# Second attention of a two-layer block: a step's jobs reordered into runs, and its PSUM copies shared anew between two engines

**Profile.** The page is one execution under the profiler, slowest core; times in us unless marked ns, Lnnn a source line. Parts: engine busy times, 40 slices in busy tenths (PEclk is TensorE's granted clock), DMA queues, the critical chain, the costliest instruction groups (busy, mean ns, idle before and its releaser), DMA issues. The chain is left out here.

```text
span 688.8 us, 15435 instructions; the slowest of 8 cores (685.3 to 688.8 us)
## 1 busy us (share of the span) xinstructions
PE 630.8 (92%) x5582; PEld 356.9 (52%) x5582; DVE 479.1 (70%) x1131; ACT 435.6 (63%) x1255; POOL 293.0 (43%) x437
## 2 busy tenths in 40 slices
PE   5689999999999797699999999999999999998777
PEld 3433323442222453366666666666766666766635
DVE  3479999888888554577766676767576767776356
ACT  2489999899999654555555555555455555555224
POOL 2002224134546100464546454646566676653104
PEclk9999999999999999899999999999999999999989
DMA  6226840000000001000000001000000000000000
GB/s 105 84 62 143 224 97 2 1 3 1 1 1 1 2 1 35 1 1 2 1 2 1 1 2 32 1 2 1 2 1 2 21 16 6 2 2 1 1 1 16
DMA packets 25729, 15.21 MB, mean 22 GB/s; under 512 B 14387, under 2 KB 23477, under 8 KB 25526
## 3 DMA queue, kind: packets, MB, share of 16 engines
q1 hardware_dynamic: 25654, 14.22, 8.7%
HBM read 10.67 MB, written 0.26 MB: 16 GB/s over the span
## 5 line engine op out<-in xcount | busy, mean ns | idle before, releaser
L791 ACT ACTIVATE a_e<-a_score,a_neg_max 128x256 f32<-128x256 f32 (+1 forms) x416 | 189.0, 614 | 17.0 <-DVE a_neg_max L886 16.9
L1690 DVE TENSOR_SCALAR_CACHE_REDUCE a_e<-a_score,mask_fill 128x577 f32<-128x577 f32 (+1 forms) x128 | 131.8, 1048 | 89.9 <-PE a_score L1453 89.9
L1635 POOL TENSOR_SCALAR a_e<-a_e,a_recip 128x1601 f32<-128x1601 f32 x64 | 102.5, 1608 | 150.3 <-DVE a_recip L1702 150.3
L886 DVE TENSOR_REDUCE a_neg_max<-a_score 128x2 f32<-128x512 f32 (+1 forms) x208 | 136.8, 682 | 34.5 <-PE a_score L688 33.5
L1543 ACT ACTIVATE a_e<-a_e,a_least 128x1601 f32<-128x1601 f32 x64 | 103.9, 1626 | 73.6 <-DVE a_least L1697 73.6
L791 ACT ACTIVATION_READ_ACCUMULATOR a_e<-a_score,a_neg_max 128x1 f32 (+1 forms) x416 | 130.9, 348 | 0.0
L1431 PE MATMUL a_bank<-ident,a_e 128*128 128x128 f32 (+1 forms) x832 | 117.5, 281 | 8.2 <-POOL a_e L1635 6.9
L1470 PE MATMUL a_out_acc<-a_eT,v 128*64 128x128 f32 (+1 forms) x1664 | 118.3, 280 | 0.0
L1431 PEld LDWEIGHTS a_bank<-ident,a_e 128*128 128x128 f32 (+1 forms) x832 | 92.0, 142 | 38.0 <-issue 25.2
L1470 PEld LDWEIGHTS a_out_acc<-a_eT,v 128*64 128x64 f32 (+1 forms) x1664 | 88.3, 136 | 27.7 <-issue 24.8
L1536 ACT ACTIVATE a_eT<-a_bank 128x512 f32<-128x512 f32 (+1 forms) x128 | 58.0, 514 | 57.0 <-PE a_bank L1431 57.0
(11 more groups left out here) (219 smaller groups left out, 655.7 us busy)
## 6 DMA issues: line engine op xcount, KB each, us to landing
a_k_op<-a_k_parts SPq DMA_DIRECT2D x28, 100.1 KB, 2.2
a_mask_i<-in_mask_BxSxS_ik SPq DMA_DIRECT2D x2, 1089.0 KB, 10.9
a_mask_i<-in_mask_BxSxS_ik SPq DMA_DIRECT2D x2, 512.0 KB, 7.8
a_ctx_rows<-in_ctx SPq DMA_DIRECT2D x2, 512.0 KB
a_wkv_in<-in_L_xattn_Wkv SPq DMA_DIRECT2D x1, 1024.0 KB
a_ctx_rows<-in_ctx SPq DMA_DIRECT2D x2, 256.0 KB, 4.9
a_wq_in<-in_L_xattn_Wq SPq DMA_DIRECT2D x1, 512.0 KB
a_w_e_in<-in_L_ffn_ew SPq DMA_DIRECT2D x1, 512.0 KB
```

The source lines that it names most:

```text
L791: ex = nc.scalar.activation(e[n % SLOTS][0:r, i, :], score[w % SCORES][0:r, i % 2, :], ACT.Exp, bias=neg_max[n % SLOTS][0:r, i:i + 1], acc ...
L886: nc.vector.tensor_reduce(neg_max[n % SLOTS][0:r, w % 2 * 2:w % 2 * 2 + 2], score[w % SCORES][0:r, :, :], AX.X, ALU.max, negate=True).then ...
L1635: nc.gpsimd.tensor_scalar(x, x, recip[u % SLOTS][:, 0:1], 1.0, ALU.mult, ALU.mult).then_inc(s_norm, 1)
L1690: nc.vector.tensor_scalar(e[u % SLOTS][:, w], taken(i, half), sh.mask_fill[:, b * QT + q:b * QT + q + 1], None, ALU.add, ALU.min, accum_ou ...
```

**Timings so far.**

| what | value |
|---|---|
| time, median of 3 (693.07 to 716.02) | 693.44 us |
| time of the profiled execution | 690.63 us |
| its span on the slowest core (685.3 to 688.8 over the cores) | 688.8 us |
| TensorE matmuls, busy | 630.8 us, 92% |
| VectorE busy | 479.1 us, 70% |
| ScalarE busy | 435.6 us, 63% |
| GpSimd busy | 293.0 us, 43% |
| scores of the second attention, first to last matmul issued | 269.8 to 628.7 us |

**Reference program.**

```python
def _L1_xattn_ref(x, context, mask, Wq, Wkv, Wout, bout):
    kv = context @ Wkv                      # context: (b, 1601, 128), Wkv: (128, 2 * 1024)
    k, v = jnp.split(kv, 2, axis=-1)
    q = x @ Wq                              # x: (b, 256, 128), layer-normed
    q, k, v = (_split_heads(q), _split_heads(k), _split_heads(v))
    dots = jnp.einsum('bhnd,bhmd->bhnm', q, k) * SCALE
    dots = dots - (1.0 - mask.astype(jnp.float32))[:, None, :, None] * MASK_NEG
    attn = jax.nn.softmax(dots, axis=-1)
    out = jnp.einsum('bhnm,bhmd->bhnd', attn, v)
    ...
    return out @ Wout + bout
```

**Modification.** TensorE's order within a step becomes: first score half, value, key and query projections, second score half, all value products, all transposes of the first head, all of the second. The copies of projected keys out of PSUM move from VectorE to ScalarE. Of the turned weights ScalarE copied all four banks of the first head and VectorE all of the second; now VectorE copies the four of the first head and the first of the second, ScalarE the remaining three. GpSimd splits a step's keys ahead of that step's normalisations, and VectorE forms the first head's reciprocal after its first copy of a step instead of after the third of the second head. The arithmetic is unchanged.

```diff
@@ step(s)
-        if s == 0:
-            return [*half[0], *k[:2], *v, *half[1], *k[2:], *other]
         end = [("project", 0, HP - 1)] if s == UNITS else []
-        return [*half[0], *first[:2], *v[:1], *first[2:], *v[1:], *pv[:4], *half[1], *pv[4:9], *second[:2], *pv[9:11],
-                *second[2:], *k[:1], *pv[11:], *k[1:], *other, *end]
+        return [*half[0], *v, *k, *other, *half[1], *pv, *first, *second, *end]
...
     def emptier(j):
-        if j[0] == "v" or (j[0] == "t" and j[2] == 0):
+        if j[0] in "vk" or (j[0] == "t" and j[2] and j[3]):
             return "act"
         return "dve"
...
@@ pv(d, t), TensorE
-                    wait_emptied(pe, ("t", d, 0, NC - 1))
+                    wait_emptied(pe, ("t", d, 1, 0))
                     wait_emptied(pe, ("t", d, 1, NC - 1))
...
@@ ScalarE
+            def copy_k(j):
+                m, r = k_jobs.index(j), CH[j[3]][1]
+                act.wait_ge(s_filled, jobs.filled(j))
+                if m >= 2:
+
+                    act.wait_ge(s_k, m - 1)
+                nc.scalar.activation(k_in[m % 2][:, 0:r], bank[jobs.bank(j)][:, 0:r], ACT.Copy,
+                                     scale=1.0 / W_SCALE).then_inc(s_emptied["act"], 1)
...
-                    elif j[0] == "t" and j[2] == 0:
+                    elif j[0] == "k":
+                        copy_k(j)
+                    elif j[0] == "t" and emptier(j) == "act":
                         copy_turned(j)
...
@@ GpSimd
-            for j in steps[0]:
-                if j[0] == "k":
-                    split_k(j)
             for s in range(UNITS):
+                for j in steps[s]:
+                    if j[0] == "k":
+                        split_k(j)
                 for u in (2 * s, 2 * s + 1):
                     pool.wait_ge(s_rec, u + 1)
                     ...
-                for j in steps[s] if s else []:
-                    if j[0] == "k":
-                        split_k(j)
...
@@ VectorE
-                elif j[0] == "k":
-                    m, r = k_jobs.index(j), CH[j[3]][1]
-                    if m >= 2:
-
-                        dve.wait_ge(s_k, m - 1)
-                    nc.vector.tensor_scalar(k_in[m % 2][:, 0:r], bk_[:, 0:r], 1.0 / W_SCALE, None,
-                                            ALU.mult).then_inc(s_emptied["dve"], 1)
...
-                    if j[0] == "t" and j[2] == 1 and j[3] == 2 and s < UNITS:
+                    if j[0] == "t" and j[2:] == (0, 0) and s < UNITS:
                         reciprocal(2 * s)
```

More of the change, by code:

```diff
@@ L1717, in _ @@
                                 least_of(s, i)
-                    elif j[0] in "tkqy" and emptier(j) == "dve":
+                    elif j[0] in "tqy" and emptier(j) == "dve":
                         empty(j)
-                    if j[0] == "t" and j[2] == 1 and j[3] == 2 and s < UNITS:
+                    if j[0] == "t" and j[2:] == (0, 0) and s < UNITS:
                         reciprocal(2 * s)
```

**Estimate beforehand.** TensorE was taken as the bound, over 31 steps of 11.4 us. Per step, -1.15 us of pauses, +0.5 for the takes and +1.15 for the banks gave +0.5, 15 us in all: 708 us, range 695 to 719.

**Effect.** Slower: a run takes 3.2% more time than it did.

The changed kernel takes 715.35 us (median of 4 runs, 715.16 to 729.06) against 693.26 us of the kernel before: slower, by a ratio of 1.0323 (95% interval 1.0299 to 1.0346). Some executions of either kernel fall in a slower state, at a lower granted clock (729.06 us here, 716.02 before); the medians hold them, the ratios and intervals leave them out. The profiled execution took 715.51 us, its span is 713.7 us on the slowest core. Busy time hardly moved: TensorE's matmuls 625.3 us (88% of the span) for 630.8, VectorE 467.8, ScalarE 445.2. What grew is the time in which TensorE waits.

The account below looks back on a forecast made before the run.

Parts of the forecast that it names:

- its direction: Whole kernel: slower by over 2% at chance 0.55, within 2% at 0.37, faster by over 2% at 0.08.
- The wait between the halves: Second score half waits for VectorE's takes: 2.65 us to fill, projections fill about 2.1, about +0.5 us a step.
- the last steps only named as worse: Last steps have no projections to fill the wait between score halves: more than +0.5 us a step, no size given.
- The run of transposes against three banks: 26 transposes in one run outpace VectorE's copies out of three banks: 3.95 us in place of 2.8, +1.15 a step.
- The pauses called issue: TensorE's pauses at borders between transposes, value products and fp16 work: 1.5 us a step, about 1.15 of it saved.
- The faster case that the prediction weighed: Copies on both engines overlap, ring costs only 0.4 us, projections cover the takes: step 10.75 us, time about 673 us.
- the first step and the end roughly cancel: End gains as value products cover a GpSimd wait; first step has four key jobs before its second half; roughly cancelling.
- the key copies' move to ScalarE: Key copies out of PSUM on ScalarE: claimed to change nothing on TensorE's chain.

**Why the prediction was right in its direction, and where its terms were off.**

Forecast were 708 us in a range of 695 to 719, slower; measured were 715.35 us. **The main cause is the one that was forecast: with all value products and transposes behind the second score half, TensorE has too little work while VectorE takes the first half out of PSUM, and waits for it.** With 6 of the 13 tiles of value products moved back between the halves and nothing else altered, the kernel took 696.61 us, which gives back 18.7 of the 22.1 us that the change had cost. **The other cost was forecast too: the 26 transposes in one run wait for VectorE's copies out of three PSUM banks.** With half of these copies left out the kernel took 698.91 us, 16.4 us less than the changed one, although writing zeros once in their place cost 3 to 4 us. The two come to more than the loss because the grouping gains something as well, some 0.65 us a step. That it is the order and not the new sharing of copies is shown by the order alone, with the copies where they had been: 736.93 us. Point by point:

- *The wait between the halves, forecast as 2.65 us to be filled, about 2.1 us of work to fill it, 0.5 us a step lost.* Right for the middle of the kernel: from the end of the first half's scores to the start of the second's 2.7 us pass in the changed kernel, and TensorE's own idle time ahead of the second is 0.55 us in the middle step that was read. But it was summed as 0.5 us over all 31 steps, with the last steps only named as worse. They were worth a term of their own: of 21.1 us lost between the first scores of the first and of the last unit, 12.8 lie in the last five steps, in which the keys' and values' projections run out and the wait grows to 2.6 us. This is the term that was sized too small.
- *What the prediction did not have: the clock.* In the last three units' steps the idle 2.6 to 2.7 us were followed by value products of 4.66, 4.73 and 4.73 us in place of 3.06, at a granted clock of 0.50 (1.2 GHz), 4.9 us in all. With products between the halves the granted clock stayed at 1.00 there. The Trainium skill, page "TensorE: Matmul & The Clock Gate", section "What's actually happening", says that a gate gives the engine half or full rate by how busy it has lately been; the 0.50 and 1.00 of these rows agree.
- *The run of transposes against three banks, forecast as 3.95 us in place of 2.8, +1.15 us a step.* The 3.95 was nearly right (3.83 measured). The spacing behind the 2.8, that of the weight loads (8 in 0.86 us), was right too: within a head a transpose starts every 0.109 us. The Trainium skill, page "TensorE: Matmul & The Clock Gate", section "LDWEIGHTS (loading the stationary operand)", gives a weight load of 128 columns 128/1.2 = 107 ns, by an estimate from it 2.8 us for 26; the 0.109 us here agree. But no run of 26 took 2.8 us. With VectorE's copies cut to half a bank it took 3.18 with its two ends and a wait of 0.21 us between the heads, and in the kernel before, four pieces took 3.40, of which 0.3 was a wait for a bank that ScalarE emptied. The banks cost at least 0.65 us against a free run, but only 0.43 us against the kernel before: this term was sized too large.
- *The pauses called issue, forecast as 1.15 us a step saved.* This is the step that failed. In a step with the same jobs, value products went from 3.45 to 3.00 us, and the projections by about 0.2; transposes gained next to nothing from standing together. Some 0.65 us a step were removed, not 1.15. The 18.3 us ahead of the transposes were idle time of the weight loads, not of the matmuls: a piece of 8 took 0.93 to 1.02 us before, 0.12 to 0.13 us each, as in the run of 26 that took 3.18. With half of VectorE's turned copies left out and products between the halves, so that most of the wait for takes and over half of that for banks are gone, the kernel took 689.06 us, 0.6% below the kernel before; the zeros cost it some 3 us. That is far from 1.15 us in 31 steps, which would be 36 us; what grouping brings with no wait at all these runs don't show.
- So it is in part luck that the time came out inside the range: two terms were too large, by 0.5 and 0.7 us a step, with opposite sign, and the 24 middle steps lost less than forecast (0.35 us each for 0.5), while the last ones lost far more. In the middle step read piece by piece, -0.65 for products and projections, +0.6 for the wait for takes and +0.43 for the transposes make +0.38 us, and the trace has +0.40 (11.43 to 11.83). The faster case that the prediction weighed does not add up as written: 11.4 less 1.15 plus 0.4 is 10.65 us a step, some 670 us, not 10.75 and 673.
- *The forecast that the first step and the end roughly cancel* held for the first two steps (23.98 us for 24.15). There the key copies' move to ScalarE did reach the chain: a query copy waited behind key copies that waited for GpSimd's splits, and TensorE stood idle for 4.62 us; this step grew by 2.6 us, and the next shrank by 2.7 us, in which TensorE had waited 3.83 us for GpSimd ahead of the first transposes. At the end it did not hold: from the last unit's first score to the last value product 27.3 us pass for 24.5 before, 2.8 us more.

Not tried: a layout in which the two halves of the scores do not share their PSUM space, so that no take need be waited for.

**What to carry to other kernels.**

When work between a producer and its consumer is regrouped, ask first what each piece was covering: a piece that looks like an interruption of TensorE may be what fills a wait on another engine, and the steps in which other filling runs out can decide. Idle time of the weight loads ("PEld") was here mostly no idle time of the matmuls; before it is booked as a gain, compare the start-to-start time of the same work in a short and in a long piece. And sum the steps by kind, since five that differ can cost more than twenty-four that are alike, as here.

**What the runs showed of the hardware that was not expected.**

- Behind idle stretches of TensorE of 1.8 to 2.7 us the granted clock fell to 0.50, for about 3 us of the value products behind them, but not always: in the changed kernel it fell after waits of 2.60, 2.69 and 2.60 us and not after 1.84 and 1.85 us; with VectorE's copies shortened it fell after 1.84 us twice and 2.68 us, and not after 2.60 us twice. What decides between them these runs don't show.
- fp32 transposes of 128 columns start 0.109 us apart within a piece, and with their borders take 0.12 to 0.13 us each in pieces of 5 and 8 as in 26. At the lower clock they are slower: in the kernel with transposes in three pieces, 12 of them took 2.55 us at 0.50 for 1.46 at 1.00. fp32 value products pay 0.15 us for each piece: 52 in one run take 3.00 us, in two pieces 3.14, in three 3.29, in four 3.45.
- VectorE's copy out of PSUM took 0.69 us for 512 columns and 0.42 for 256: 0.27 us more for 256 columns more, so that by an estimate about 0.15 us does not grow with the columns.
- While GpSimd wrote zeros for 3.84 us, a VectorE operation on 128x4 elements took 3.69 us, for 0.17 where GpSimd wrote none; ahead of the second attention that cost 3 to 4 us.
